# Four token tiles of a fused attention and FFN kernel, transposed by DMA or by TensorE

### What does this kernel compute?

```python
# B=8, S=2048, H=4096, D=1024
x = x + layernorm(attn(layernorm(x)))
x = x + layernorm(ffn(layernorm(x)))

def attn(x):
    qkv = einsum('bsc,cf->bsf', x, Wqkv) + bqkv      # 4096 -> 3 x 1024
    q, k, v = split(qkv)
    p = softmax(einsum('bqd,bkd->bqk', q, k) / sqrt(D))
    return einsum('bqk,bkd->bqd', p, v) @ Wo + bo    # 1024 -> 4096

def ffn(x):                                          # 16 groups of 256 channels
    t = x[:, perm].reshape(-1, 16, 256)
    t = gelu(einsum('bhd,hdm->bhm', t, up))          # 256 -> 1024
    t = einsum('bhm,hmd->bhd', t, down)              # 1024 -> 256
    return t.reshape(-1, 4096)[:, argsort(perm)]
```

### What was edited?

The sixteen blocks of tiles 8 to 11 leave TensorE's and ScalarE's lists. SyncE's queue, in the odd jobs 3, 5, 7 and 9, waits for the normalised tile and issues four DMA transposes of 128 x 1024, which write straight into the unit's A matrices. The next tile that uses the buffer is loaded when these have landed, and the unit's sums and first product wait for them, by two counting semaphores that also count the stores of tiles 12 and 13.

```diff
 def blocks_after(j, m):
...
-    if j % 2 == 1 and 1 <= s <= 4 and M5 <= m <= M3:
-        out.append((7 + s, m - M5))
...
-        s_hs = [sem(f"h{i}_stored") for i in range(2)]
+        s_xT = [sem(f"xb{i}_read") for i in range(2)]
...
                     if 1 <= s <= 6:
                         t = 9 + s
                         if t < 14:
-                            g.wait_ge(s_tp.h, moved(t - 2))
+                            g.wait_ge(s_xT[t % 2].h, 64 * (t // 2 - 4))
                         else:
-                            g.wait_ge(s_hs[t % 2].h, 16)
+                            g.wait_ge(s_xT[t % 2].h, 144)
                         load_x8(t)
...
+                    if j % 2 == 1 and 3 <= j <= 9:
+                        t = 8 + (j - 3) // 2
+                        sy.wait_ge(s_h1.h, 32 + t - 8 + 1)
+                        for b in range(4):
+                            sy.dma_start_transpose(a_at(t, b), xb[t % 2][:, b * 1024:(b + 1) * 1024]
+                                                   ).then_inc(s_xT[t % 2].h, 16)
                     store_job(j)
...
                     if j in (0, 1, 20, 21):
-                        if m == M4:
+                        if m == M4 and un == 2:
+                            tn.wait_ge(s_xT[0].h, 128)
+                            tn.wait_ge(s_xT[1].h, 128)
+                        elif m == M4:
                             tn.wait_ge(s_te.h, moved(13 if un == 3 else 4 * un + 3))
...
                     if s == 9:
-                        v.wait_ge(s_te.h, moved(11))
+                        v.wait_ge(s_xT[0].h, 128)
+                        v.wait_ge(s_xT[1].h, 128)
                         v.wait_ge(s_pm.h, made(18, M4))
                         a_sum(2, "S5")
```

More of the change, by code:

```diff
@@ L595, in store_h @@
                     sy.wait_ge(s_h1.h, 32 + t - 8 + 1)
-                    sy.dma_start(out=h_hh[t - 12], in_=xb[t % 2][:]).then_inc(s_hs[t - 12].h, 16)
+                    sy.dma_start(out=h_hh[t - 12], in_=xb[t % 2][:]).then_inc(s_xT[t - 12].h, 16)
                 for j in range(NJ):
@@ L611, in _ @@
                         for i in range(2):
-                            sy.wait_ge(s_hs[i].h, 16)
+                            sy.wait_ge(s_xT[i].h, 144)
                             sy.wait_ge(s_pm.h, made(19, i))
```

### What does the profiler show before the change?

The page is one execution under the profiler, slowest core; times in us unless marked ns, Lnnn a source line. Parts: engine busy times, 40 slices in busy tenths (PEclk is TensorE's granted clock), DMA queues, the critical chain, the costliest instruction groups (busy, mean ns, idle before and its releaser), DMA issues.

```text
span 1611.7 us, 32287 instructions; the slowest of 8 cores (1599.3 to 1611.7 us)
## 1 busy us (share of the span) xinstructions
PE 1536.9 (95%) x12246; PEld 1182.6 (73%) x12288; DVE 857.0 (53%) x1424; ACT 653.1 (41%) x820; POOL 205.6 (13%) x371
## 2 busy tenths in 40 slices
PE   2889999998999999999999999989999999999995
PEld 2778999887888888854444444434688888888884
DVE  6575666674634434331562633727546656655655
ACT  3331322114010111121452443524767777776775
POOL 4100101010101111010010111101001111211110
PEclk8989999999999999999999999999999999999997
DMA  9995798988698885699376994988976668767755
GB/s 140 165 166 88 122 147 156 174 142 147 116 161 117 132 131 92 124 190 171 79 130 114 182 159 82 199 181 253 308 246 173 185 190 173 211 188 197 182 128 212
DMA packets 156070, 260.10 MB, mean 161 GB/s; under 512 B 99760, under 2 KB 107952, under 8 KB 144304
## 3 DMA queue, kind: packets, MB, share of 16 engines
q0 software_dynamic: 42640, 175.13, 58.2%
q1 hardware_dynamic: 113280, 82.90, 20.9%
HBM read 284.21 MB, written 80.74 MB: 226 GB/s over the span
## 4 chain that ended last, share of the span: by engine, by line
PE 84%; DMA 9%; DVE 3%; issue 2%; ACT 1%; POOL 0%; DVEq 0%; POOLq 0%; ACTq 0%; SPq 0%
PE bank L813 31%; PE ps_f L974 14%; PE ps_m L960 14%; PE ps_p L906 9%; PE ps_p L891 7%; PE ps_s L861 6%; DMA xb<-x 4%; DMA x_scr<-u 2%; DMA u<-x 2%; PE ps_g L771 2%; PE ps_t L745 1%; DMA xh<-h_scr 1%; DMA fb<-wk 1%; DVE pb L1434 1%; DVE obl L1588 1%
## 5 line engine op out<-in xcount | busy, mean ns | idle before, releaser
L813 PE MATMUL bank<-A,fb 128*128 128x256 bf16 x2816 | 317.9, 273 | 1.5 <-DVE A L1238 1.5
L813 PEld LDWEIGHTS bank<-A,fb 128*128 128x128 bf16 x2816 | 275.7, 98 | 34.0 <-issue 1.7
L1155 ACT ACTIVATE midT<-ps_m 128x1024 bf16<-128x1024 f32 x256 | 248.0, 1020 | 117.0 <-PE ps_m L960 116.7
L960 PE MATMUL ps_m<-h2T,ud_sb 128*128 128x256 bf16 x2048 | 244.5, 273 | 0.5 <-ACT midT L1155 0.5
L974 PE MATMUL ps_f<-ud_sb,midT 128*128 128x256 bf16 x2048 | 244.3, 273 | 0.0
L813 PE MATMUL bank<-S,fb 128*128 128x256 bf16 x2112 | 242.3, 273 | 1.1 <-ACT sd L1031 1.1
L906 PE MATMUL ps_p<-wo_sb,oT 128*128 128x512 bf16 x1004 | 222.9, 380 | 6.7 <-DVE pb L1434 5.7
L813 PEld LDWEIGHTS bank<-S,fb 128*128 128x128 bf16 x2112 | 205.3, 98 | 24.6 <-issue 1.4
L960 PEld LDWEIGHTS ps_m<-h2T,ud_sb 128*128 128x128 bf16 x2048 | 200.1, 98 | 24.4 <-issue 0.8
L974 PEld LDWEIGHTS ps_f<-ud_sb,midT 128*128 128x128 bf16 x2048 | 200.3, 98 | 23.2
L906 PEld LDWEIGHTS ps_p<-wo_sb,oT 128*128 128x128 bf16 x1024 | 100.2, 98 | 127.4 <-issue 7.3
(11 more groups left out here) (108 smaller groups left out, 1420.2 us busy)
## 6 DMA issues: line engine op xcount, KB each, us to landing
out<-ob POOLq DMA_DIRECT2D x56, 512.0 KB, 4.3
fb<-wk POOLq DMA_DIRECT2D x32, 512.0 KB, 10.7
fb<-wv POOLq DMA_DIRECT2D x32, 512.0 KB, 9.0
x_scr<-u POOLq DMA_DIRECT2D x16, 1024.0 KB, 16.5
xf<-x_scr SPq DMA_DIRECT2D x16, 1024.0 KB, 6.8
ud_sb<-ud_scr SPq DMA_DIRECT2D x16, 1024.0 KB, 20.1
xq<-x_scr POOLq DMA_DIRECT2D x56, 256.0 KB, 5.7
u<-x POOLq DMA_DIRECT2D x13, 1024.0 KB, 13.8
```

The lines of the kernel that those rows point to most:

```text
L813: i = tn.matmul(to, b_form(s, m)[:, ct, :], a_form(un, m)[:, ct, :], start=(fresh and ct == 0), stop=(ct == 15), skip_group_check=not fresh)
L960: i = tn.matmul(ps_m[h][:, mi, :], up_sb[gi][:, kt, mt, :], h2T[:, 2 * gi + kt, :], start=(kt == 0), stop=(kt == 1))
L1155: s.activation(midT[gg % 2][:, 4 * h:4 * h + 4, :], ps_m[h][:], AF.Gelu).then_inc(s_gel.h, 1)
```

### What were the times without the change?

| | before |
|---|---|
| time, median of three runs | 1617.81 us (1616.56 to 1618.67) |
| time of the profiled execution | 1613.26 us |
| its span on the slowest core | 1611.7 us |
| TensorE matmul busy | 1536.9 us (95%) |
| VectorE busy | 857.0 us (53%) |
| ScalarE busy | 653.1 us (41%) |
| ScalarE copies of transposed blocks (L998) | 64, 62.5 us, mean 1026 ns |
| DMA, share of 16 engines | GpSimd's queue 58.2%, the hardware queues 20.9% |

### Did it help?

The kernel now needs 1.2% more time.

The changed kernel is slower: 1636.88 us (median of four runs) against 1617.18 us for the kernel before; the ratio is 1.0116, with a 95% interval of 1.0088 to 1.0144. By the ratio that is about 19 us. The profiled execution took 1630.07 us, with a span of 1628.5 us on the slowest core, core 4, which was also the slowest before (1611.7 us).

The account below looks back on a forecast made before the run. The prediction took TensorE to set the pace where the change acts, busy 25.00 of 25.00 us. From 1617.8 us it took 7.0 us of removed blocks and added 1 us for the bursts: 1611.8 us, range 1607 to 1621 us.

Parts of the forecast that it names:

- The gain: On TensorE's path, taking out sixteen transposed blocks, four for each of four tiles, at 0.44 us each saves 7.0 us.
- the cost of a burst: Four DMA transposes beside the weight load waited for last: it lands 3 to 6 us later, about 1 us lost overall.
- The DMA share of 0.96: From 221 to 246 us, where the change acts, the DMA engines were read as already 0.96 busy.
- no other wait: Beyond the delayed weight load, the change was said to put no wait on TensorE's path; no cost was added.
- The slack: At the third burst's place, the weight load may land about 4.9 us later before TensorE waits at the pair's fourth product.
- The rival: All four bursts: weight loads about 9 us late, 4 us beyond slack, 16 us lost, 1627 us; slower by over 0.2%: 0.18.

### Why was the prediction wrong?

The forecast was 1611.8 us, faster; the kernel became slower, 1636.88 us against 1617.18 us (ratio 1.0116, 1.0088 to 1.0144).

**The main cause** is that a DMA transpose, in a stage whose DMA engines are already full of weight loads, costs the engines far more than a plain copy of the same bytes, and the weight loads that TensorE depends on land late. TensorE then waits for them: 21.1 us on the slowest core between 140 and 320 us, where it had not waited at all. With the transposes replaced by plain copies of the same bytes on the same queue with the same waits, the ratio to the kernel before is 1.0033 instead of 1.0116. With the tile load not waiting for the transfers, so that more of them overlap, plain copies gave 1617 us, level with the kernel before, and transposes 1673.6 us. The transposing is not the whole loss. With TensorE's blocks removed and no transfer put in, the ratio is 0.9945; from there to 1.0116 it is about 28 us, of which about 14 came with plain copies too, from their bytes and from the tile load that waits for them, and about 13 only with transposing.

- **The gain was right.** The sum took 16 blocks of 0.44 us, 7.0 us, off TensorE's path. With the blocks gone and no DMA put in (ScalarE copied the tiles instead) the kernel took 1602.51 us against 1613.3 us, ratio 0.9945 (0.9923 to 0.9966), which holds the 7.0 us.
- **The step that failed is the cost of a burst, the four transposes of one tile.** The prediction took its size from the last stage, with four transposes issued over 9.01 us and one landed in 3.7 us, gave the weight load 3 to 6 us of delay, and put the price of all four bursts at 1 us. TensorE waited 21.1 us: 0, 5.7, 1.5 and 13.9 us after the four bursts. The bursts were issued over 21.8, 22.9, 18.6 and 33.7 us, a transpose landed after 12.9 us in the median and 30.6 at most, and the loads of v weights landed after 14.3 us in the median instead of 9.0 (12.3 with plain copies). A landing time from a stage with other traffic beside it was no price for this one. The 3.7 us was not even that of the burst issued over 9.01 us, whose four transposes landed as follows (min/median/max us):

```profile
DMA to landing us min/median/max: 3.5/6.9/9.4
```

- **A landing time was the wrong measure, too.** Plain copies in the same places landed after 21.9 us in the median on one core, later than the transposes, and cost about 13 us less. The DMA share of 0.96 was read and then not used in the sum.
- **What a burst cost in DMA time.** In the 150 to 300 us stretch the hardware queue's share rose from 8.9% to 41.9%: 150 x 0.33 / 16 = 3.1 us of packet time on all sixteen engines for each transpose, 12 us a burst, into steps of 26 us that had, from 170 us on, 0.90 to 1.00 of their DMA time taken. Plain copies of the same size took 150 x (0.225 - 0.089) / 16 = 1.3 us each.
- **A wait was put at nothing.** The prediction says that no other wait is put on TensorE's path. But the tile load now waits for the transposes, and the weight load that is needed last stands behind it in GpSimd's queue. At the fourth burst that queue stood still for 28.13 us, the weight load went out about 14 us late, at 284.26 us, and TensorE waited 8.98 us. In the kernel before, moving the tile load ahead of that weight load, without such a hold, cost a ratio of 1.0052 (1.0008 to 1.0097).
- **The slack was misread too.** The prediction gave the weight load 4.9 us, up to the product that uses its sums, 5.2 us behind the start of a row of products at 226.65 us. That row starts with the pair's second product, so the one that uses the sums is the fifth; the fourth stops first. It adds to the bank of the pair's first product, so ScalarE must have copied that bank out, and this copy waits for a VectorE output that is queued behind the sums. In the changed kernel the sums began at 204.04 us and the held product at 207.53, 3.49 us later. It stands 3.66 us behind the start of its row, so the same count for the kernel before is 226.65 + 3.66 - 3.49 - 224.57 = 2.25 us of slack, an estimate.
- **The rival was near in size, and in part in kind.** It had each weight load about 9 us late, 4 us beyond the slack in all four bursts, and 1627 us. The time was 10 us more than that, and the waits were not even: none after the first burst, 13.9 us after the fourth. Part of the rest is in the clock: after TensorE's stops the granted clock read 0.50 to 0.68 of full speed, and the same products were busy 5.2 us longer.
- **The new wait costs at the fourth burst and still protects.** With it the transposes cost a ratio of 1.0116, or 1.013 when they read another matrix; without it, 1.0379. With plain copies there is nothing to protect from: 1.0033 with it, and about 1.00 without (two executions).

The Trainium skill, in "Advanced Engine Details and Errata", section "X-Bar Transpose (TRN2)", says that "TRN2 transpose DMAs are as fast as regular DMAs". This case's measurements differ: beside these loads the same bytes took 3.1 us of packet time as a transpose and 1.3 us as a plain copy, and with nothing held back a transpose landed after 30.8 us in the median and a plain copy after 15.1 (slowest core of each), and the measurement decides. The Trainium skill's "DMA: Bandwidth & Descriptors", section "Issuing engines are not separate DMA queues", says that DMAs from different issuing engines share the same sixteen DMA engines and interleave there. The trace agrees: loads on GpSimd's queue landed after 9.4 us beside plain copies on SyncE's queue and after 22.3 us beside transposes there.

What stays open is how a transpose comes to hold the engines. In the last stage, beside loads and stores that keep their type, transposes land in 3.5 us in the median (1165 to 1300 us of the changed kernel) and TensorE's first product of each group waits for 0.5 us in that whole stage; here the traffic beside them is mostly loads that turn f32 into bf16 on the way. Whether it is that kind of load, or only how much of it there is, was not tried. Nor was B12 put ahead of the tile load in GpSimd's queue, which would show what the hold alone costs in the changed kernel.

### What carries over to other kernels?

Before work is moved from TensorE to DMA, add the DMA time of the new transfers to the DMA share of the stage in which they will run, and price them under that stage's traffic and not another's; a transpose took 2.4 times the packet time of a plain copy here. Look also at what stands behind a load in its queue: a wait put on the tile load held a weight load that TensorE needed. Where loads have only about 2 us of slack, as here, even plain copies ate the 9 us that the removed work had given. And a wait that keeps a large load away from slow transfers can be worth more than the wait costs, so test before taking it out.

### What did the runs show of the hardware that was not expected?

- DMA engines that are occupied and move little: with transposes in flight the share read 0.93 to 1.64 at 46 to 49 GB/s, and in the run without the wait 1.22 at 22 GB/s. With plain copies in their place the same core read 1.06 at 177 GB/s over 190 to 230 us, against 1.30 at 79 GB/s.
- More overlap made it much worse: sixteen transposes of the same size landed after 12.9 us in the median with the tile load held back and after 30.8 us without (slowest core of each), and the loss grew from 19 us to 61 us.
- Short stops of TensorE were followed by a lower granted clock: after 5.7 us without work it read 0.63 of full speed from 205 to 210 us and 0.68 from 210 to 215 us, between the two levels of 2.4 and 1.2 GHz, and full again from 215 us. In the stop of 9.0 us before 301.69 us it read 0.51 from 295 to 300 us, and 0.50 from 300 to 305 us, the lower level.
